# A column scan on TensorE, written out step by step or as an engine loop over two steps

**Trace summary.** How to read it: one execution, slowest core, us unless ns; L and a number is a source line. 1 busy time by engine, 2 the same in 40 slices (tenths; PEclk the granted TensorE clock), 3 DMA queues, 4 the chain that set the end, 5 groups by cost and what they waited for, 6 DMA issues and landing times.

```text
span 330.4 us, 18938 instructions; the slowest of 8 cores (321.4 to 330.4 us)
## 1 busy us (share of the span) xinstructions
PE 282.1 (85%) x8558; PEld 249.7 (76%) x8558; DVE 246.8 (75%) x1330; ACT 64.1 (19%) x155; POOL 67.8 (21%) x150
## 2 busy tenths in 40 slices
PE   5559884875899988888888889998999899999886
PEld 5444341432599988888888889998999899999885
DVE  2565688688787877777777778787788778877776
ACT  5555848484591000000000000000000000000000
POOL 7451326227401000000000000122222222222121
PEclk9996999799899999999999999999999999999999
DMA  7998000000000000000000000001001010101011
GB/s 185 264 292 282 6 1 2 0 1 0 2 5 6 4 5 4 4 5 4 4 6 5 4 4 5 6 4 37 22 19 35 5 36 6 37 4 38 4 37 34
DMA packets 5312, 11.76 MB, mean 36 GB/s; under 512 B 1112, under 2 KB 1264, under 8 KB 5232
## 3 DMA queue, kind: packets, MB, share of 16 engines
q1 hardware_dynamic: 5232, 10.56, 10.5%
HBM read 8.46 MB, written 2.10 MB: 32 GB/s over the span
## 4 chain that ended last, share of the span: by engine, by line
PE 73%; DVE 10%; issue 8%; SPq 3%; DMA 3%; ACT 2%; POOL 0%; DVEq 0%; POOLq 0%; ACTq 0%
PE ps_out L721 32%; PE ps_out L720 31%; PE ps_out L618 4%; PE ps_out L710 4%; DMA other_sb<-x_other 3%; SPq L308 2%; ACT signs_sb L563 1%; SPq L309 1%; DVE cube L1053 1%; PE ps_values L664 1%; DVE spread L1045 1%; DVE rstd L770 1%; DVE cube L1072 1%; DVE below_flags L1011 1%; PE ps_out L634 1%
## 5 line engine op out<-in xcount | busy, mean ns | idle before, releaser
L720 PE MATMUL ps_out<-state,w_hi 128*128 128x48 bf16 x3968 | 218.4, 183 | 10.5 <-issue 9.4
L721 PE MATMUL ps_out<-state,w_lo 128*128 128x48 bf16 x3968 | 217.6, 183 | 8.2 <-issue 7.9
L721 PEld LDWEIGHTS ps_out<-state,w_lo 128*128 128x128 f16 x3968 | 207.5, 96 | 12.0 <-issue 11.3
L720 PEld LDWEIGHTS ps_out<-state,w_hi 128*128 128x128 f16 x3968 | 207.3, 95 | 12.1 <-issue 9.7
L1104 DVE TENSOR_REDUCE y<-ps_out 128x16 f32<-128x48 f32 x310 | 72.3, 235 | 49.4 <-PE ps_out L721 48.1
L1091 DVE TENSOR_TENSOR state<-state 128x32 f32<-128x32 f32 (+1 forms) x368 | 73.0, 198 | 4.3
L482 POOL TENSOR_SCALAR out_sb<-state,state_scale 128x128 f32<-128x128 f32 x32 | 12.0, 376 | 208.8 <-DVE state L1091 197.1
L1110 DVE SCALAR_TENSOR_TENSOR bent<-y,slope 128x48 f32<-128x48 f32 x186 | 49.0, 264 | 2.3
L1127 DVE SCALAR_TENSOR_TENSOR state<-bent,w_unit,state 128x48 f32<-128x48 f32 x183 | 48.1, 263 | 0.0
L618 PE MATMUL ps_out<-ones_bf 128*128 128x512 bf16 x136 | 38.4, 423 | 0.0
L710 PE MATMUL ps_out<-bias_places,bias_parts 128*128 128x48 bf16 x310 | 31.2, 195 | 0.8 <-DVE y L1104 0.6
(11 more groups left out here) (199 smaller groups left out, 186.3 us busy)
## 6 DMA issues: line engine op xcount, KB each, us to landing
w_raw<-w_t SPq DMA_DIRECT2D x8, 512.0 KB, 13.5
x_sb<-x_own SPq DMA_DIRECT2D x8, 256.0 KB, 7.3
other_sb<-x_other SPq DMA_DIRECT2D x8, 256.0 KB, 7.9
out_cols<-out_sb SPq DMA_DIRECT2D x7, 256.0 KB, 2.3
out_cols<-out_sb SPq DMA_DIRECT2D x1, 192.0 KB, 1.9
params<-gates SPq DMA_DIRECT2D x1, 60.0 KB, 6.1
bias_rows<-conv_bias SPq DMA_DIRECT2D x3, 4.0 KB
out_cols<-out_sb SPq DMA_DIRECT2D x1, 48.0 KB, 1.5
```

The costliest lines, as they stand in the source:

```text
L720: pe.matmul(out_tile(q, o), w_hi[:, k, lanes], parts, start=False, stop=False)
L721: last = pe.matmul(out_tile(q, o), w_lo[:, k, lanes], parts, start=False, stop=ends)
```

**Old kernel.**

- time, median of 3 runs: 331.15 us (328.92 to 332.6)
- the profiled execution: its own time: 332.34 us
- its span on the slowest core (core 0): 330.4 us
- spans of the 8 cores: 321.4 to 330.4 us
- PE busy in the span: 282.1 us (85%), 8558 products
- DVE busy: 246.8 us (75%)
- ACT busy, POOL busy: 64.1 us, 67.8 us
- the chain that ended last: PE 73%, DVE 10%, issue 8%

**Task.**

```python
def _L3_conv_ref(feature, conv_w, conv_b, prelu_a):
    Wc = conv_w[:, :, 0, 4]
    def step(prev, x_i):
        y = jnp.einsum('oc,nch->noh', Wc, prev) + conv_b[None, :, None]
        y = jnp.where(y >= 0, y, prelu_a * y)
        cur = y + x_i
        return (cur, cur)
    x = jnp.moveaxis(feature, 3, 0)
    _, fwd_rest = jax.lax.scan(step, x[0], x[1:])
    fl = jnp.concatenate([x[0:1], fwd_rest], axis=0)
    _, bwd_rest = jax.lax.scan(step, fl[-1], fl[:-1], reverse=True)
    out = jnp.concatenate([bwd_rest, fl[-1:]], axis=0)
    return jnp.moveaxis(out, 0, 3)
...
x = x + _L3_conv_ref(_gn(x), L3_conv_conv_w, L3_conv_conv_b, L3_conv_prelu_a)
```

**Modification.** TensorE's 62 written-out steps become an engine loop of 31 turns on TensorE alone, with two steps in its body. The loop's first instruction is placed at the first slot of a block of instructions (head_slot 0), and each turn begins with a hint that names the loop's own closing branch (hint_back_edge). As the body is the same in every turn, its waits are on constants: TensorE waits for a semaphore to reach 1 and takes the 1 off with the first product behind the wait. The parts of the column go to two buffers in turn (now), since the body can name only fixed addresses; the state of the columns loses its parts, and ScalarE copies each new column from the buffer to it, or, scaled, to the output in the backward half (GpSimd did that before). ScalarE's preparation of columns 8 to 31 and of the skip path is spread over the first twelve steps. TensorE's waits for the reading of each bank become one wait, for bank 2, ahead of the first bias; the bias of bank 3 comes after the first products of bank 2.

```diff
-    UNITS = ((0, None), (1, None), (2, None), (3, None), (2, 0), (3, 0), (1, 0), (0, 0), (0, 1), (4, None), (1, 1),
+    UNITS = ((0, None), (1, None), (2, None), (2, 0), (3, None), (3, 0), (1, 0), (0, 0), (0, 1), (4, None), (1, 1),
              (0, 2), (1, 2), (2, 1), (2, 2), (3, 1), (3, 2), (4, 1), (4, 2), (4, 0))
...
-        state = sb("state", [P, COLS, CT, PARTS, ROWS])
+        state = sb("state", [P, COLS, CT, ROWS])
+        now = sb("now", [P, 2, CT, PARTS, ROWS])
...
-            for w in range(COLS - 1, 0, -1):
-
-                pool.wait_ge(state_ready, (2 * (COLS - 1) - w + 1) * len(GROUPS))
-                unscaled(w, out_unscaled)
-                pool.wait_ge(out_unscaled, COLS - w)
+            for i in range(COLS - 2, STEPS - 1):
+
+                w = scan_column(i)
+                pool.wait_ge(carried, i + 2)
                 pool.tensor_tensor(out_sb[:, w, :, :], out_sb[:, w, :, :], x_sb[:, :, w, :], ALU.add)\
                     .then_inc(out_ready, 1)
...
+            for ct in range(CT):
+                normed(NORM_PASSES[0], ct)
+            act.wait_ge(first_ready, 1)
+            act.activation(out_sb[:, 0, :, :], now[:, 0, :, 0, :], ACT.Copy, scale=state_scale[:, 0:1]).then_inc(carried, 1)
+            for i in range(STEPS - 1):
+                w = scan_column(i)
+                act.wait_ge(new_ready, (i + 1) * len(GROUPS))
+                fresh = now[:, (i + 1) % 2, :, 0, :]
+                if i < COLS - 2:
+                    act.activation(state[:, w, :, :], fresh, ACT.Copy).then_inc(carried, 1)
+                else:
+                    act.activation(out_sb[:, w, :, :], fresh, ACT.Copy, scale=state_scale[:, 0:1]).then_inc(carried, 1)
+                if i < NORM_STEPS:
+                    for ct in range(i * CT // NORM_STEPS, (i + 1) * CT // NORM_STEPS):
+                        normed(NORM_PASSES[1], ct)
+                elif i < NORM_STEPS + CT:
+                    if i == NORM_STEPS:
+                        act.wait_ge(norm_ready, POOL_NORMS)
+                        act.wait_ge(late_norm_ready, CT * len(NORM_PASSES))
+                    gated_skip(i - NORM_STEPS)
...
-            def unit_products(i, q, j, last_j):
-                w = scan_column(i - 1) if i > 0 else 0
+            def unit_products(b, q, j, last_j, taken):
                 for o in range(BANKS[q].start, BANKS[q].stop):
                     lanes = slice(o * P, (o + 1) * P)
                     for k in range(GROUPS[j].start, GROUPS[j].stop):
-                        parts = upper[:, w, k, :, :, 1].rearrange("p s r -> p (s r)")
+                        parts = upper[:, b, k, :, :, 1].rearrange("p s r -> p (s r)")
                         ends = (j, o, k) == (last_j, BANKS[q].stop - 1, GROUPS[j].stop - 1)
-                        pe.matmul(out_tile(q, o), w_hi[:, k, lanes], parts, start=False, stop=False)
+                        first = pe.matmul(out_tile(q, o), w_hi[:, k, lanes], parts, start=False, stop=False)
+                        if taken is not None:
+                            first.then_inc(taken, -1)
+                            taken = None
                         last = pe.matmul(out_tile(q, o), w_lo[:, k, lanes], parts, start=False, stop=ends)
                 return last
...
-            for i in range(STEPS):
-                waited = set()
-                for q, j in UNITS:
-                    if j is None:
-                        if i > 0:
-
-                            pe.wait_ge(y_ready, (i - 1) * len(BANKS) + q + 1)
-                        else:
-
-                            pe.wait_ge(affine_ready, 1)
-                        bias_products(q)
-                        continue
-                    if j not in waited:
-
-                        pe.wait_ge(state_ready, i * len(GROUPS) + j + 1)
+            pe.wait_ge(w_lo_done, CT)
+            pe.wait_ge(affine_ready, 1)
+            with nc.Fori(0, STEPS // 2, engines=[mybir.EngineType.PE], hint_back_edge=True,
+                         head_slot={mybir.EngineType.PE: 0}):
+                for b in range(2):
+                    waited = set()
+                    for q, j in UNITS:
+                        if j is None:
+                            if q == 0:
+                                pe.wait_ge(banks_read[b], 1)
+                            product = bias_products(q)
+                            if q == 0:
+                                product.then_inc(banks_read[b], -1)
+                            continue
+                        if j not in waited:
+
+                            pe.wait_ge(parts_ready[j], 1)
+                        last = unit_products(b, q, j, ends_with[q], None if j in waited else parts_ready[j])
                         waited.add(j)
-                    if i == 0:
-                        pe.wait_ge(w_lo_done, GROUPS[j].stop)
-                    last = unit_products(i, q, j, ends_with[q])
-                    if j == ends_with[q]:
-                        last.then_inc(bank_done, 1)
+                        if j == ends_with[q]:
+                            last.then_inc(bank_done, 1)
...
+                if q == 0 and i > 0:
+
+                    dve.wait_ge(carried, i)
+                if w == 0:
+                    dve.scalar_tensor_tensor(out_sb[:, w, tiles, :], bent[:, tiles, :], side[:, 0:1], out_sb[:, w, tiles, :],
+                                             ALU.mult, ALU.add).then_inc(new_ready, 1)
+                else:
+                    dve.scalar_tensor_tensor(now[:, (i + 1) % 2, tiles, 0, :], bent[:, tiles, :], w_unit[:, 0:1],
+                                             state[:, w, tiles, :], ALU.mult, ALU.add).then_inc(new_ready, 1)
```

More of the change, by code:

```diff
@@ L246, in gated_norm_and_column_scan_kernel @@
         rest_ready = sem("rest_ready")
-        state_ready = sem("state_ready")
-        first_unscaled = sem("first_unscaled")
+        parts_ready = [sem(f"parts_ready{j}") for j in range(len(GROUPS))]
+        banks_read = [sem(f"banks_read{b}") for b in range(2)]
+        first_ready = sem("first_ready")
+        carried = sem("carried")
         first_gated = sem("first_gated")
-        out_unscaled = sem("out_unscaled")
         out_ready = sem("out_ready")
@@ L260, in gated_norm_and_column_scan_kernel @@
         NORM_PASSES = ((3, 8), (8, COLS))
+        NORM_STEPS = 4
         BIAS_LANES = tuple(32 * part for part in range(PARTS))
@@ L283, in gated_norm_and_column_scan_kernel @@
         act_signs = signs_sb[:, :]
-        upper = state[:, :, :, :, :].rearrange("p w c s r -> p (w c s r)").bitcast(bf16)\
-            .rearrange("p (w c s r two) -> p w c s r two", w=COLS, c=CT, s=PARTS, two=2)
+        upper = now[:, :, :, :, :].rearrange("p b c s r -> p (b c s r)").bitcast(bf16)\
+            .rearrange("p (b c s r two) -> p b c s r two", b=2, c=CT, s=PARTS, two=2)
         def scan_column(i):
@@ L473, in _ @@
             for w in range(1, POOL_NORMS + 1):
-                pool.tensor_tensor(state[:, w, :, 0, :], x_sb[:, :, w, :], over_rows(g_scale), ALU.mult)\
+                pool.tensor_tensor(state[:, w, :, :], x_sb[:, :, w, :], over_rows(g_scale), ALU.mult)\
                     .then_inc(norm_scaled, 1)
                 pool.wait_ge(norm_scaled, w)
-                pool.tensor_tensor(state[:, w, :, 0, :], state[:, w, :, 0, :], over_rows(g_shift), ALU.add)\
+                pool.tensor_tensor(state[:, w, :, :], state[:, w, :, :], over_rows(g_shift), ALU.add)\
                     .then_inc(norm_ready, 1)
-            def unscaled(w, done):
-                return pool.tensor_scalar(out_sb[:, w, :, :], state[:, w, :, 0, :], state_scale[:, 0:1], 0.0,
-                                          ALU.mult, ALU.add).then_inc(done, 1)
             pool.wait_ge(skip_done, CT)
-            unscaled(0, first_unscaled)
-            pool.wait_ge(first_unscaled, 1)
+            pool.wait_ge(carried, 1)
             pool.tensor_tensor(out_sb[:, 0, :, :], out_sb[:, 0, :, :], x_sb[:, :, 0, :], ALU.add).then_inc(first_gated, 1)
-            for w in range(COLS - 1, 0, -1):
-                pool.wait_ge(state_ready, (2 * (COLS - 1) - w + 1) * len(GROUPS))
-                unscaled(w, out_unscaled)
-                pool.wait_ge(out_unscaled, COLS - w)
+            for i in range(COLS - 2, STEPS - 1):
+                w = scan_column(i)
+                pool.wait_ge(carried, i + 2)
                 pool.tensor_tensor(out_sb[:, w, :, :], out_sb[:, w, :, :], x_sb[:, :, w, :], ALU.add)\
@@ L595, in _ @@
                 worked = work_until(WORK_UNTIL[layer][-1])
[L598 to L606, removed]
@@ L607, in _, with normed, gated_skip @@
-            act.wait_ge(late_norm_ready, CT * len(NORM_PASSES))
-            for ct in range(CT):
+            def normed(span, ct):
+                first, end = span
+                act.activation(state[:, first:end, ct, :], x_sb[:, ct, first:end, :], ACT.Identity,
+                               scale=g_scale[:, 0, ct:ct + 1], bias=g_shift[:, 0, ct:ct + 1])\
```

(45 more changed lines are left out.)

**Forecast.** TensorE was taken to bound the kernel in the scan. From 331.15 us, less 18 to 27.5 us of gaps, came 303.7 to 313.2 us; its middle, 308.5, plus 6 us for the loop gave 314.5 us, between 304 and 332.

**Outcome.** Run time went down by 5.5%.

The changed kernel takes 313.23 us (median of 4 runs, 310.45 to 315.39), the kernel before 330.54 us beside it, so 17.3 us less. The ratio, worked out from the fast executions alone (which leaves out the one at 315.39 us), is 0.9445, 95% interval 0.9335 to 0.9555. The span of its profiled execution is 313.1 us on the slowest core (305.3 to 313.1 us).

A forecast was written before the change was run, and what follows sets the result against it.

The forecast's parts named there:

- TensorE's gaps on "issue" are late instructions, and a kept loop loses them: In the scan, TensorE idles 17.3 us on "issue" before 40 products, read as late instruction streaming; a two-step loop avoids it.
- A step without stalls takes 3.42 to 3.58 us, so 18 to 27.5 us go: Scan steps average 3.88 us; two single steps took 3.42 and 3.58 us, so 60 steps save 18 to 27.5 us.
- The loop costs 6 us: TensorE's loop adds 30 taken branches at an estimated 0.2 us, half hidden, plus decrements and one jump in: 6 us.
- All else lies off the path, and VectorE keeps its chain: ScalarE's copies, GpSimd's lost operation and bank 3's later bias product lie off the path; VectorE's chain stays; no time charged.
- Slower if the body isn't kept: 344 to 362 us: Each TensorE back edge waits for a piece, 31 us over 30: about 362 us, or 344 without the gaps; slower 0.17.
- the 1.04 us reckoned for one: Instruction queue's time per piece, from 1.3% of 16 engines' 330.4 us over 66 pieces; charged per unkept back edge.

**Why the prediction was right on the time, and where two of its terms were wrong.**

The kernel became 17.3 us faster (330.54 to 313.23 us, ratio 0.9445) because TensorE's two-step loop stays in its instruction memory, where the written-out scan was streamed in and stalled TensorE at most borders of its pieces of 256 instructions. With the loop alone undone the stalls came back (16.3 us of waits on "issue" in the products of the steps, 67 pieces instead of 4) and the kernel took 337.82 us, 1.039 times the kernel before; with the loop and without the hint, on the same chip, it took 311.31 us. The loop is worth 26.5 us. It is not the loop as a form: with ten steps in its body, which was fetched anew in every turn, the kernel took 349.08 us. With six steps in the body, which stay, TensorE waited on "issue" only in the first turn, while the body came in, and in the steps behind the loop (3.4 us in all). The change's new form of waits took part of the gain back, which is why the net is smaller.

Point by point, as the prediction had it:

- **TensorE's gaps on "issue" are late instructions, and a kept loop loses them.** Right. 43 of 51 distances between the long gaps of the kernel before (core 0) are exactly 128 products, 256 instructions; in the changed kernel the gaps are gone and the instruction queue moved 4 pieces instead of 66. The Trainium skill, page "Runtime: NRT & Kernel Launch", section "Instruction fetch mechanics", states blocks of 16 KiB or 256 instructions, and the trace agrees (1.08 MB in 66 pieces). The same section of the Trainium skill calls the cost of a block's border mostly hidden; here it isn't: a border within the products put up to 0.78 us between two starts that usually lie 0.025 us apart.
- **A step without stalls takes 3.42 to 3.58 us, so 18 to 27.5 us go.** Right in size: the borders' surplus in the kernel before was 22.8 to 28.1 us a core (mean 25 us), and the loop's two forms, written out and kept, lie 26.5 us apart. The net step came to 3.55 us, as 3.41 and 3.68 in turn.
- **The loop costs 6 us: 30 back edges of 0.2 us, with the decrements and the jump inside that price.** This step was mis-sized in both its parts. The branch itself does take 0.22 us in the trace of the change, but it runs ahead of queued products: in the loop with six steps in its body two steps around a back edge took 7.09 us and two within the body 7.07 us, so 30 edges are 1 us at most. Without the hint a turn of two steps took 7.07 us instead of 7.10, so even this is the hint's price. The decrements, which had no price of their own, cost more. A product that takes the 1 off a semaphore no longer carries the wait for it: the trace has 259 semaphore instructions on TensorE instead of 14, and a step's first product starts 0.15 us after VectorE's part instead of 0.06 us. 62 times 0.09 us are 5.6 us, an estimate, and the step does hang on that wait once the stalls are gone. In the loop, with the decrement moved to the next product, the scan fell from 220.5 to 217.4 us; in that kernel half of the steps have 0.05 us, and the other half are held by the back edge and its hint.
- **All else lies off the path, and VectorE keeps its chain.** Right: written out, with waits that count up instead of being taken off, all the rest of the change (ScalarE's copies, the two buffers, the order of the products) cost nothing (ratio 0.9958, 0.9903 to 1.0013), where with the decrements it was 1.039.
- **So the sum came out by two errors that balance, and that is luck.** 6 us for the back edges were about 5 too many, and the waits' form took about 5. Added up from the traces: a mean surplus of 25 us before, less 5.6 us for the waits and 1 us for the edges, is about 18.4 us by this estimate, and the scan did shrink by 18.5 us (239.0 to 220.5 us).
- **Slower if the body isn't kept: 344 to 362 us.** It did not happen with two steps, about 540 instructions, but the mechanism is real: with ten steps in the body, about 2,700 instructions, the kernel took 349.08 us, and waits of 1.9 to 2.2 us on "issue" stood at the heads behind the back edges. That time lies in the range by other terms than the forecast's: five edges, each about twice the 1.04 us reckoned for one, gaps that stay, and the slow waits. The same section of the Trainium skill gives TensorE 2,048 instructions; the runs agree, with about 1,600 kept (11 pieces) and about 2,700 not (71 pieces). The Trainium skill says there, too, that a branch out of a window of two blocks must fetch its target first; with six steps in the body, over six blocks, the back edge went further than that and the body was not fetched again, so here the measurement decides.

Three things stay open: the part of the 4.4% between the two written-out forms, with decrements and with counted waits, that is not in the scan (8 of 14 us are); what the loop's placement at a block's first slot is worth; and what the loop takes with the decrement moved and the hint left out.

**What to carry to other kernels.**

When a long written-out stretch of TensorE shows gaps on "issue", measure their distance in instructions: an even 256 means the stream of instructions, and a loop whose whole body stays in TensorE's instruction memory removes them, while a body that is too large adds its back edges to them. Before turning waits into "wait for 1 and take it off", look whether the wait can still ride on the instruction behind it: put the decrement on a later instruction, and compare the number of semaphore instructions in the two traces. A stall that goes uncovers the next wait, so price that one too. For a body that stays in memory, try the loop without the hint.

**What the runs showed of the hardware that was not expected.**

- The instruction pieces arrive about every 3.4 to 4.5 us and take 0.9 to 1.5 us each in the records of the queue, and still the borders stop TensorE by up to 0.75 us each in the kernel before: the moving of the bytes takes less than the time between borders.
- A back edge whose target is kept costs 0.02 to 0.03 us with the hint and nothing that shows without it (7.10 and 7.07 us a turn, on different chips): the branch takes 0.22 us, but ahead of queued products. One whose target is not kept costs 2.0 to 2.4 us even with the hint, and there the branch itself takes 2.1 to 2.5 us.
- The hint delays a turn's head: it starts 0.17 us after the last product with the hint, 0.07 us without it. With the decrement moved to the second product this delay is no longer covered by the wait for VectorE.
- A wait of its own ahead of a product adds 0.09 us between VectorE's end and the product (0.15 instead of 0.06 us), against the same wait carried by the product's own load.
